# Where the routing weights are turned in two expert stages, and when GpSimd begins to split weights

## The chip, the cores and the metric

The kernel runs on the eight cores of one Trainium2 chip. No core sends anything to another: core 2b and core 2b+1 hold the two halves of the tokens of batch entry b and do the same program on different data. A time is the device time of the slowest core, in microseconds (us). Each core has TensorE (PE: matmuls; PEld is its weight load), VectorE (DVE), ScalarE (ACT), GpSimd (POOL) and SyncE (SP, which issues the loads). The engines run on their own and wait for one another by semaphores.

## The reference

Two transformer layers, each an attention and a feed-forward step with adaptive layer norms. The change touches only the two feed-forward steps, which are mixtures of experts (shapes are per batch entry or per core where given):

```python
# layer 0, 4x512 tokens, D = 128: 8 experts of width 256 and a shared one
scores  = softmax(xt @ gate_w.T)
_, indices = top_k(scores + gate_bias, 2)
combine = (one_hot(indices, 8) * take_along_axis(scores, indices)[..., None]).sum(axis=1)
for e in range(8):
    y = y + (silu(xt @ w1[e].T) * (xt @ w3[e].T)) @ w2[e].T * combine[:, e:e + 1]
out = y + mlp(xt, sw1, sw2, sw3)

# layer 1, 64 experts of width 64 and a shared one of width 256
scores  = sigmoid(xf @ router_w.T)                  # grouped top 8 of 64, see choose() below
combine = zeros((T, 64)).at[arange(T)[:, None], tidx].add(tw)
for e in range(64):
    routed += combine[:, e][:, None] * (relu(xf @ up_w[e]) ** 2 @ down_w[e])
out = routed + relu(xf @ shared_up_w) ** 2 @ shared_down_w
```

## The kernel before

Both expert stages keep features on the partitions and tokens on the columns. A *unit* is 128 rows of expert width. Every matmul is done as products of values that are split into a rounded part (`_hi`) and the rest (`_lo`).

**The weights of the combination.** `Router.project` makes the logits, `choose` works out on DVE which experts a token goes to and with what weight, and leaves the weights in the tile `r_stack` with tokens on the partitions (its last two instructions are lines 1441 and 1443, each of which adds one to the semaphore `stacked`). `turn` transposes `r_stack` on PE (line 1360) into a PSUM bank, after a wait for `stacked`. `copy_turned` copies that to the tile `m_CT` (line 1366: ACT in layer 0, DVE in layer 1) and raises `ready`. Only with `m_CT` can PE multiply the combination of an expert: a matmul with `select` spreads one expert's weights over all partitions (line 1540 in layer 0, line 1669 in layer 1).

**Layer 0, `add_gated_moe`**: 18 units, the first two (`NSH`) of the shared expert. For unit u, PE makes A(u) with three products (lines 1480 to 1482), then B3(u) with three, then for every second routed unit a combination, then `lower(u - 3)` with three products. ACT makes silu of A(u) and the rounded hidden values (`m_hid_hi`, line 1555). DVE multiplies B3(u) by the silu (`m_scaled`, line 1593; for the two shared units directly `m_hidden`, line 1587), takes the rest after rounding (`m_hid_lo`, line 1578), and multiplies by the combination (`m_hidden`, line 1598). DVE does all of `choose` before its first product. GpSimd meanwhile splits the up weights of layer 1: nine pieces, each a cast (`up_hi<-raw`, line 1856) and a subtraction (`up_lo<-raw,up_hi`, line 1865), as the loads issued by SP land; then it makes three diagonals for the next layer norm. `mod_next.multiply` on PE (after unit 4) and `mod_next.finish` on DVE (after unit 6) work out the modulation of layer 1 in between.

**Layer 1, `add_squared_moe`**: 34 units in 17 steps m of two. `raise_up(m)` makes six products on PE, ACT keeps the relu (line 1690) and later squares it (line 1694). After all 17 steps PE turns the weights, does six idle products (`keep_clock`, line 67, results unused), waits for `ready`, and goes through the closing loop: `combine(m + 1)`, then `lower(m)` (line 1652), while DVE multiplies C(m) by the squares (`m_hidden`, line 1715). `early` says after which step ACT squares which earlier one.

The order of each engine's work is the order in which the code is written; nothing is scheduled by a planner.

Of the kernel before, what the change touches and what calls it, by code (L numbers as in the profile page):

```python
# [43 lines left out]
NSH = 2  # L44
# [1443 lines left out]
def add_gated_moe(nc, ps, xP, h, h_hi, h_lo, gate_w, bias, gate, w_hi, w_lo, down_hi, down_lo, down_last, select, mod_next, spread, k, start):  # L1488

    with ExitStack() as ctx:
        sb = lambda n, s, d=F32: ctx.enter_context(nc.sbuf_tensor(f"m0_{n}", s, d))
        sem = lambda n: nc.alloc_semaphore(f"m0_{n}")
        OUT = ps[:, 0, :]
        A, B3, C = (lambda u: ps[:, 1 + u % 2, :]), (lambda u: ps[:, 3 + u % 2, :]), (lambda u: ps[:, 5 + u // 2 % 2, :])
        CT = sb("CT", [P, T], F32R)
        acts, scaled, hidden = (sb(n, [P, 2, T]) for n in ("acts", "scaled", "hidden"))
        hid_hi, hid_lo = (sb(n, [P, LAG, T], F32R) for n in ("hid_hi", "hid_lo"))  # L1500
        up_ready, up3_ready, comb_ready, act_ready = sem("up"), sem("up3"), sem("cb"), sem("act")
        gated, hidden_ready, hi_ready, lo_ready, down_done = sem("gt"), sem("hid"), sem("hhi"), sem("hlo"), sem("dn")
        router = Router(nc, ctx, "r0", False, T, h, gate_w, bias, CT, ps[:, 7, :], k)
        split = SplitInput(nc, "m0", h, h_hi, h_lo)
        mod_next = mod_next(ctx, ps[:, 7, :])
        block = ctx.enter_context(nc.Block())

        @block.sync
        def _(sp):
            start["sync"](sp)  # L1510

        @block.tensor
        def _(pe):
            def lower(u):
                if u == NU0 - 1:
                    for half in range(2):
                        tokens = slice(half * TQ, (half + 1) * TQ)
                        pe.wait_ge(hidden_ready, NU0 + half)
                        pe.matmul(OUT[:, tokens], down_last, hidden[:, u % 2, tokens], start=False, stop=True, skip_group_check=True).then_inc(down_done, 1)
                    return  # L1520
                pe.wait_ge(hi_ready, u + 1)
                lower_products(pe, OUT, down_hi[:, u, :], down_lo[:, u, :], hid_hi[:, u % LAG, :], hid_lo[:, u % LAG, :], lo_ready, u + 1,
                               u == 0, False).then_inc(down_done, 1)

            router.project(pe)
            for u in range(NU0):
                wait_past(pe, act_ready, u - 1)
                if u == 0:
                    first_products(pe, A(0), w_hi[:, 0, 0, :], w_lo[:, 0, 0, :], split).then_inc(up_ready, 1)
                else:  # L1530
                    three_products(pe, A(u), w_hi[:, u, 0, :], w_lo[:, u, 0, :], h_hi[:], h_lo[:]).then_inc(up_ready, 1)
                wait_past(pe, gated, u - 1)
                three_products(pe, B3(u), w_hi[:, u, 1, :], w_lo[:, u, 1, :], h_hi[:], h_lo[:]).then_inc(up3_ready, 1)
                if u == NSH - 1:
                    router.turn(pe)
                if u == NSH:
                    pe.wait_ge(router.ready, 1)
                if u >= NSH and u % 2 == 0:
                    wait_past(pe, hidden_ready, u - 2)
                    pe.matmul(C(u), select[:, (u - NSH) // 2, :], CT[:], start=True, stop=True).then_inc(comb_ready, 1)  # L1540
                if u >= LAG:
                    lower(u - LAG)
                if u == NSH + 2:
                    mod_next.multiply(pe)
                if u == NU0 - 2:
                    spread.rows(pe, ps[:, 7, :])
            for u in range(NU0 - LAG, NU0):
                lower(u)

        @block.scalar  # L1550
        def _(act):
            def round_hidden(u):
                act.wait_ge(hidden_ready, u + 1)
                wait_past(act, down_done, u - LAG + 1)
                act.copy(hid_hi[:, u % LAG, :], hidden[:, u % 2, :]).then_inc(hi_ready, 1)  # L1555

            split.round(act)
            router.activate(act)
            for u in range(NU0):
                if u == NSH:  # L1560
                    router.copy_turned(act)
                if u == NSH + 1:
                    mod_next.silu(act)
                act.wait_ge(up_ready, u + 1)
                wait_past(act, gated, u - 1)
                act.activation(acts[:, u % 2, :], A(u), ACT.Silu).then_inc(act_ready, 1)
                if u > 0:
                    round_hidden(u - 1)
                if u == NU0 - 2:
                    spread.keep(act, ps[:, 7, :])  # L1570
            load_table(act, k, ACT.Sqrt)

        @block.vector
        def _(ve):
            def split_hidden(u):
                ve.wait_ge(hi_ready, u + 1)
                wait_past(ve, down_done, u - LAG + 1)
                ve.tensor_tensor(hid_lo[:, u % LAG, :], hidden[:, u % 2, :], hid_hi[:, u % LAG, :].bitcast(F32), ALU.subtract).then_inc(lo_ready, 1)  # L1578

            split.subtract(ve)  # L1580
            router.choose(ve)
            for u in range(NU0):
                ve.wait_ge(act_ready, u + 1)
                ve.wait_ge(up3_ready, u + 1)
                if u < NSH:
                    wait_past(ve, hi_ready, u - 1)
                    ve.tensor_tensor(hidden[:, u % 2, :], B3(u), acts[:, u % 2, :], ALU.mult).then_inc(gated, 1)
                    ve.wait_ge(gated, u + 1)
                    ve.sem_inc(hidden_ready, 1)
                    if u > 0:  # L1590
                        split_hidden(u - 1)
                    continue
                ve.tensor_tensor(scaled[:, u % 2, :], B3(u), acts[:, u % 2, :], ALU.mult).then_inc(gated, 1)
                split_hidden(u - 1)
                ve.wait_ge(comb_ready, (u - NSH) // 2 + 1)
                ve.wait_ge(gated, u + 1)
                for tokens in ((slice(0, T),) if u < NU0 - 1 else (slice(0, TQ), slice(TQ, T))):
                    ve.tensor_tensor(hidden[:, u % 2, tokens], C(u)[:, tokens], scaled[:, u % 2, tokens], ALU.mult).then_inc(hidden_ready, 1)  # L1598
                if u == NSH + 4:
                    mod_next.finish(ve)  # L1600
        @block.gpsimd
        def _(pool):
            router.zero(pool)
            start["gpsimd"](pool)
            pool.wait_ge(mod_next.ready, 1)
            spread.diagonals(pool)

        def add_experts(ve, x_ready):
            for half in range(2):
                tokens = slice(half * TQ, (half + 1) * TQ)  # L1610
                ve.wait_ge(down_done, NU0 + half)
                ve.scalar_tensor_tensor(out=xP[:, tokens], in0=OUT[:, tokens], scalar=gate, in1=xP[:, tokens], op0=ALU.mult, op1=ALU.add).then_inc(x_ready, 1)

        return add_experts


def add_squared_moe(nc, ps, xP, h, h_hi, h_lo, gate_w, bias, gate, w_hi, w_lo, down, down_loaded, select, k, out):

    STEPS = NU1 // 2
    with ExitStack() as ctx:  # L1620
# [21 lines left out]
        def _(pe):  # L1642
# [30 lines left out]
            for m in range(STEPS):  # L1673
                raise_up(m)
                if m == 5:
                    lower(0)
            router.turn(pe)
            keep_clock(pe, k, C(2), 6)
            pe.wait_ge(router.ready, 1)
            combine(1)  # L1680
            for m in range(1, STEPS):
                if m + 1 < STEPS:
                    combine(m + 1)
                lower(m)

        @block.scalar
        def _(act):
            def keep(m):
                act.wait_ge(up_ready, m + 1)
                act.activation(acts[:, m, :], A(m), ACT.Relu).then_inc(act_ready, 1)  # L1690

            def square(m):
                act.wait_ge(act_ready, m + 1)
                act.activation(acts[:, m, :], acts[:, m, :], ACT.Square).then_inc(squared, 1)

            split.round(act)
            router.activate(act)
            early = {1: 0, 14: 1}
            for m in range(STEPS):
                keep(m)  # L1700
                if m in early:
                    square(early[m])
            for m in range(len(early), STEPS):
                square(m)
# [371 lines left out]
```

## Time and profile before

| | us |
|---|---|
| median of 3 runs | 278.37 |
| the 3 runs | 277.85, 278.37, 281.79 |
| the profiled execution's own time | 279.33 |
| span of its slowest core, core 1 | 277.5 |
| spans of the other cores | 275.2 to 276.5 |
| PE busy in core 1's span | 249.2 (90%) |
| DVE, ACT, POOL busy | 174.9, 145.6, 131.0 |

The span runs from a core's first instruction to its last. All moments below are counted from the start of the span of the core that is named; where none is named it is core 1. In rows of a timeline the first number is the start, the second how long the instruction (or the run of equal ones, xN) took, and in square brackets stands how long the engine had been idle before it and which instruction ended that.

### The profile page before, as it was taken

To read this page: it belongs to the slowest core of one execution; us is meant where nothing else is said; L and a number is where in the kernel's file an instruction comes from. 1 tells how busy PE (TensorE), PEld (TensorE's weight loads), DVE (VectorE), ACT (ScalarE), POOL (GpSimd) and SP (SyncE) were. 2 spreads that over 40 slices of the span, in tenths; PEclk is the share of its full clock that TensorE was granted. 3 is DMA by queue.
4 is the path that set the end of the run, shared out by engine and by line. 5 is a ranking of instruction groups with operands and counts; after the bars stand their busy time and mean duration, and the time that the engine had idled before them with its cause. 6 is when DMAs were issued, how large, how long until landed. Compare 5 with 4: busy or idle time off the path is not lost. (4 is left out here: it accounts for less than half of the span.)

```text
span 277.5 us, 4835 instructions; the slowest of 8 cores (275.2 to 277.5 us)
## 1 busy us (share of the span) xinstructions
PE 249.2 (90%) x1671; PEld 188.9 (68%) x1671; DVE 174.9 (63%) x421; ACT 145.6 (52%) x272; POOL 131.0 (47%) x192
## 2 busy tenths in 40 slices
PE   1599788899999869999978999999999999799996
PEld 1435654556556548888855677789989885599894
DVE  0528564675521689999985696878768562571663
ACT  4530363445483455545634856765646556578900
POOL 9523979768951059960062278548866400000000
PEclk9999999999999999999999999999999999999999
DMA  6575041402200043200010800000000000000000
GB/s 118 162 187 167 6 148 41 150 4 78 78 7 2 0 151 93 81 0 1 2 38 30 293 1 0 1 2 0 2 2 2 0 2 0 2 0 2 1 0 19
DMA packets 6055, 13.02 MB, mean 47 GB/s; under 512 B 1808, under 2 KB 3472, under 8 KB 5904
## 3 DMA queue, kind: packets, MB, share of 16 engines
q1 hardware_dynamic: 6032, 12.72, 15.5%
q8 instruction: 13, 0.21, 0.3%
q14 instruction: 10, 0.08, 0.1%
HBM read 12.59 MB, written 0.13 MB: 46 GB/s over the span
## 5 line engine op out<-in xcount | busy, mean ns | idle before, releaser
L614 ACT ACTIVATE cau_pT<-ps 128x512 f32<-128x512 f32 (+1 forms) x48 | 24.4, 528 | 29.7 <-PE ps L508 29.3
L672 DVE TENSOR_REDUCE cau_negmax<-ps 128x2 f32<-128x256 f32 (+3 forms) x32 | 25.6, 821 | 12.0 <-PE ps L484 11.8
L1186 DVE CUSTOM_DVE_ANT_0 ps<-ps,rel_diag 128x512 f32<-128x512 f32 x32 | 22.3, 700 | 15.4 <-PE ps L900 14.0
L1090 ACT ACTIVATE rel_probs<-ps,rel_negmax 128x512 f32<-128x512 f32 x32 | 21.9, 689 | 11.7 <-DVE rel_negmax L1186 11.2
L1865 POOL TENSOR_TENSOR up_lo<-raw,up_hi 128x512 fp32r<-128x512 f32 (+1 forms) x18 | 24.1, 1340 | 1.4
L1095 ACT COPY rel_pT<-ps 128x512 f32<-128x512 f32 x31 | 18.1, 583 | 11.8 <-PE ps L981 11.8
L1480 PE MATMUL ps<-h_hi,up_hi 128*128 128x512 f32 (+1 forms) x68 | 23.6, 346 | 0.0
L1482 PE MATMUL ps<-h_hi,up_lo 128*128 128x512 f32 (+1 forms) x68 | 23.0, 338 | 0.0
L1481 PE MATMUL ps<-h_lo,up_hi 128*128 128x512 f32 (+1 forms) x68 | 23.0, 338 | 0.0
L67 PE MATMUL ps<-idle 128*128 128x256 bf16 x130 | 18.5, 273 | 1.6 <-DVE ln_modulated L342 1.2
L981 PE MATMUL ps<-const,rel_probs 128*128 128x128 f32 x128 | 19.2, 274 | 0.1
L1555 ACT CAST m_hid_hi<-m_hidden 128x512 fp32r<-128x512 f32 x17 | 10.6, 621 | 13.6 <-DVE m_hidden L1598 11.1
L1652 PE MATMUL ps<-m_hidden,down 128*128 128x256 f32 x64 | 16.7, 383 | 0.6 <-DVE m_hidden L1715 0.6
L946 PE MATMUL ps<-pe,rel_g 128*128 128x132 f32 x128 | 17.2, 276 | 0.0
L981 PEld LDWEIGHTS ps<-const,rel_probs 128*128 128x128 f32 x128 | 14.6, 140 | 2.1 <-issue 0.5
L946 PEld LDWEIGHTS ps<-pe,rel_g 128*128 128x128 f32 x128 | 15.6, 190 | 0.2
L67 PEld LDWEIGHTS ps<-idle 128*128 128x128 bf16 x130 | 12.2, 99 | 4.8 <-DVE ln_modulated L342 1.8
L1715 DVE TENSOR_TENSOR m_hidden<-ps,m_acts 128x512 f32<-128x512 f32 x16 | 11.0, 692 | 6.9 <-PE ps L1669 5.6
L1856 POOL CAST up_hi<-raw 128x512 fp32r<-128x512 f32 (+1 forms) x18 | 11.9, 659 | 5.2 <-DMA raw<-in_up 3.6
L1340 POOL MEMSET r_stack<- 128x512 f32 (+1 forms) x2 | 0.8, 418 | 28.3 <-POOLq L167 28.3
L1578 DVE TENSOR_TENSOR m_hid_lo<-m_hidden,m_hid_hi 128x512 fp32r<-128x512 f32 x17 | 13.4, 790 | 1.1
L1480 PEld LDWEIGHTS ps<-h_hi,up_hi 128*128 128x128 f32 x68 | 12.8, 189 | 1.3
(303 smaller groups left out, 675.9 us busy)
## 6 DMA issues: line engine op xcount, KB each, us to landing
raw<-in_up SPq DMA_DIRECT2D x8, 512.0 KB, 4.2
down<-in_down SPq DMA_DIRECT2D x1, 2176.0 KB, 9.5
wqk<-in_wqk SPq DMA_DIRECT2D x2, 512.0 KB, 6.1
raw<-in_down SPq DMA_DIRECT2D x2, 512.0 KB, 3.6
wmod<-in_wmod SPq DMA_DIRECT2D x2, 384.0 KB, 7.3
const_own<-in_own SPq DMA_DIRECT2D x1, 522.0 KB, 5.3
raw<-in_pe SPq DMA_DIRECT2D x1, 512.0 KB, 3.2
raw<-in_wp SPq DMA_DIRECT2D x1, 512.0 KB, 4.0
```

The source lines that it names most:

```text
L67: pe.matmul(bank[:, 0:TQ], k["idle"][:, 0:P], k["idle"], start=True, stop=True, skip_group_check=True)
L614: act.activation(pT[:, (g * HG + h) % NPT, kind * T:kind * T + w], exp_bank(n)[:, 0:w], ACT.Exp).then_inc(exp_ready, 1)
L672: ve.tensor_reduce(negmax[:, i, col:col + QW + 1:QW], ps[:, first:first + 2, 0:(i + 1) * P], AX_X, ALU.max, negate=True).then_inc(max_read ...
L946: mm = pe.matmul(DIAG[:, i, m * REG:(m + 1) * REG], g32[n % 3][:, lo:lo + P], pe_32[:, m, keys], start=True, stop=True, skip_group_check=True)
L981: tr = pe.transpose(bank[:, jj * TQ + i * P:jj * TQ + (i + 1) * P], probs[:, n % 2, i, j * P:(j + 1) * P], k["ident"])
L1090: act.activation(probs[:, n % 2, i, :], S(i), ACT.Exp, bias=negmax[:, n, i:i + 1], scale=-1.0).then_inc(exp_ready, 1)
L1095: act.copy(pT[:, n % NPT, 2 * half:2 * half + 2, :].rearrange("p j q -> p (j q)"), TURN).then_inc(copied, 1)
L1186: ve.tensor_tensor_reduce(S(i), S(i), diag_of(n, i), -1.0, -NEG, ALU.add, ALU.min, negmax[:, n, i:i + 1]).then_inc(max_ready, 1)
L1480: pe.matmul(out, w_hi, h_hi, start=True, stop=False, skip_group_check=True)
L1481: pe.matmul(out, w_hi, h_lo, start=False, stop=False, skip_group_check=True)
L1482: return pe.matmul(out, w_lo, h_hi, start=False, stop=True, skip_group_check=True)
L1865: pool.tensor_tensor(parts[n][1][:, to], src, rounded.bitcast(F32), ALU.subtract).then_inc(raw_split, 1)
```

## The change

In layer 0 the turning of the weights moves on PE from after B3(1) to between A(2) and B3(2), and GpSimd waits for `stacked` before its first split. In layer 1 the turning moves from after step 16 to after step 13; the first two combinations move from after the turning to between step 15 and step 16; the six idle products go; and ACT squares steps 1 and 2 after steps 7 and 11, and step 3 after step 14, where it squared only step 1 after step 14.

```diff
@@ add_gated_moe, tensor
                 else:
                     three_products(pe, A(u), w_hi[:, u, 0, :], w_lo[:, u, 0, :], h_hi[:], h_lo[:]).then_inc(up_ready, 1)
+                if u == NSH:
+                    router.turn(pe)
                 wait_past(pe, gated, u - 1)
                 three_products(pe, B3(u), w_hi[:, u, 1, :], w_lo[:, u, 1, :], h_hi[:], h_lo[:]).then_inc(up3_ready, 1)
-                if u == NSH - 1:
-                    router.turn(pe)
                 if u == NSH:
                     pe.wait_ge(router.ready, 1)
@@ add_gated_moe, gpsimd
             router.zero(pool)
+            pool.wait_ge(router.stacked, 2)
             start["gpsimd"](pool)
@@ add_squared_moe, tensor
                 raise_up(m)
                 if m == 5:
                     lower(0)
-            router.turn(pe)
-            keep_clock(pe, k, C(2), 6)
-            pe.wait_ge(router.ready, 1)
-            combine(1)
+                if m == STEPS - 4:
+                    router.turn(pe)
+                if m == STEPS - 2:
+                    pe.wait_ge(router.ready, 1)
+                    combine(1)
+                    combine(2)
             for m in range(1, STEPS):
-                if m + 1 < STEPS:
+                if 2 < m + 1 < STEPS:
                     combine(m + 1)
                 lower(m)
@@ add_squared_moe, scalar
-            early = {1: 0, 14: 1}
+            early = {1: 0, 7: 1, 11: 2, 14: 3}
```

PE in layer 0, around the turning (line 1360). A(2) waits for `m0_act` (the silu of unit 0), B3(2) for `m0_gt` (DVE's product of unit 0), the turning for `r0_stacked`:

```order
 L1481 MATMUL ps<-h_lo,up_hi 128x512
 L1482 MATMUL ps<-h_hi,up_lo 128x512
+L1480 MATMUL ps<-h_hi,up_hi 128x512 [waits m0_act]
+L1481 MATMUL ps<-h_lo,up_hi 128x512
+L1482 MATMUL ps<-h_hi,up_lo 128x512
 L1360 MATMUL ps<-const,r_stack 128x128 [waits r0_stacked]
 L1360 MATMUL ps<-const,r_stack 128x128 x3
-L1480 MATMUL ps<-h_hi,up_hi 128x512 [waits m0_act]
-L1481 MATMUL ps<-h_lo,up_hi 128x512
-L1482 MATMUL ps<-h_hi,up_lo 128x512
 L1480 MATMUL ps<-h_hi,up_hi 128x512 [waits m0_gt]
 L1481 MATMUL ps<-h_lo,up_hi 128x512
```

The three products of A(2) now come ahead of the wait for `r0_stacked`; B3(2) still follows the turning.

PE in layer 1 before, from the last three products of step 16 into the closing loop:

```order
L1480 MATMUL ps<-h_hi,up_hi 128x256
L1481 MATMUL ps<-h_lo,up_hi 128x256
L1482 MATMUL ps<-h_hi,up_lo 128x256
L1360 MATMUL ps<-const,r_stack 128x128 x2
L67 MATMUL ps<-idle 128x256 x6
L1669 MATMUL ps<-m_CT,select 128x256 x4
L1652 MATMUL ps<-m_hidden,down 128x256 x2
```

And with the change, from the last three products of step 15 to the first `lower` of the closing loop (line numbers are one higher; the two turning matmuls stand two steps further up):

```order
L1480 MATMUL ps<-h_hi,up_hi 128x256
L1481 MATMUL ps<-h_lo,up_hi 128x256
L1482 MATMUL ps<-h_hi,up_lo 128x256
L1670 MATMUL ps<-m_CT,select 128x256 x4
L1480 MATMUL ps<-h_hi,up_hi 128x256
L1481 MATMUL ps<-h_lo,up_hi 128x256
L1482 MATMUL ps<-h_hi,up_lo 128x256
L1480 MATMUL ps<-h_hi,up_hi 128x256
L1481 MATMUL ps<-h_lo,up_hi 128x256
L1482 MATMUL ps<-h_hi,up_lo 128x256
L1653 MATMUL ps<-m_hidden,down 128x256 x2
L1670 MATMUL ps<-m_CT,select 128x256 x2
```

The four matmuls of the first two combinations now have step 16's six products between them and the first `lower`, which waits for DVE's product of the first combination.

## Rows read from the trace of the kernel before

**Rows 1.** Spans and granted TensorE clock of the cores

```profile
core 1: 277.5 us, clock 1.000
...
core 5: 276.2 us, clock 1.000
```

**Rows 2.** Timeline of core 1, all engines, around layer 0's turning

```profile
100.02 0.61 POOL L1856 CAST up_hi<-raw 128x512 fp32r<-128x512 f32 x1 [3.58 <-DMA raw<-in_up]
...
100.08 0.59 DVE L1407 SCALAR_TENSOR_TENSOR r_comb<-r_rep,r_score 128x32 f32<-128x32 f32 x1
...
100.71 1.30 POOL L1865 TENSOR_TENSOR up_lo<-raw,up_hi 128x512 fp32r<-128x512 f32 x1
...
100.92 1.13 DVE L1443 TENSOR_TENSOR r_stack<-r_comb,r_stack 128x32 fp32r<-128x32 f32 x1
...
102.11 0.66 PE L1360 MATMUL ps<-const,r_stack 128*128 128x128 f32 x4 [2.26 <-DVE r_stack L1443]
...
102.87 0.69 DVE L1587 TENSOR_TENSOR m_hidden<-ps,m_acts 128x512 f32<-128x512 f32 x1 [0.21 <-DVE m_hidden L1587]
...
103.28 0.58 ACT L1366 CAST m_CT<-ps 128x512 fp32r<-128x512 f32 x1
...
103.99 0.41 PE L1540 MATMUL ps<-m_CT,select 128*128 128x512 f32 x1
```

**Rows 3.** Timeline of core 5, the same place, VectorE and GpSimd

```profile
99.13 0.19 DVE L1407 SCALAR_TENSOR_TENSOR r_comb<-r_rep,r_score 128x32 f32<-128x32 f32 x1
...
99.57 0.19 DVE L1443 TENSOR_TENSOR r_stack<-r_comb,r_stack 128x32 fp32r<-128x32 f32 x1
...
100.45 0.61 POOL L1856 CAST up_hi<-raw 128x512 fp32r<-128x512 f32 x1 [4.97 <-DMA raw<-in_up]
...
100.58 0.69 DVE L1587 TENSOR_TENSOR m_hidden<-ps,m_acts 128x512 f32<-128x512 f32 x1 [0.21 <-DVE m_hidden L1587]
...
101.41 1.58 DVE L1578 TENSOR_TENSOR m_hid_lo<-m_hidden,m_hid_hi 128x512 fp32r<-128x512 f32 x1
```

**Rows 4.** Timeline of core 2, the same place, GpSimd and VectorE

```profile
100.31 0.61 POOL L1856 CAST up_hi<-raw 128x512 fp32r<-128x512 f32 x1 [4.68 <-DMA raw<-in_up]
...
100.74 0.69 DVE L1587 TENSOR_TENSOR m_hidden<-ps,m_acts 128x512 f32<-128x512 f32 x1 [0.21 <-DVE m_hidden L1587]
...
101.58 1.27 DVE L1578 TENSOR_TENSOR m_hid_lo<-m_hidden,m_hid_hi 128x512 fp32r<-128x512 f32 x1
```

**Rows 5.** VectorE timelines of cores 1, 5, 2: their last routed products in layer 0

```profile
139.30 0.75 DVE L1598 TENSOR_TENSOR m_hidden<-ps,m_scaled 128x256 f32<-128x256 f32 x2
...
138.00 0.75 DVE L1598 TENSOR_TENSOR m_hidden<-ps,m_scaled 128x256 f32<-128x256 f32 x2
...
137.86 0.75 DVE L1598 TENSOR_TENSOR m_hidden<-ps,m_scaled 128x256 f32<-128x256 f32 x2
```

**Rows 6.** Core 1 in windows: PE, PEld, DVE, ACT, POOL busy; PEclk; DMA; GB/s

```profile
117.00:124.00 7.00, 7.00 (x32) 5.81 (x31) 6.75 (x13) 2.85 (x5) 5.18 (x7) 1.00 0.00 0
...
257.20:274.90 17.70, 17.66 (x92) 15.33 (x92) 10.22 (x15) 6.36 (x13) 0.00 (x0) 1.00 0.00 0
```

**Rows 7.** TensorE timeline of core 1, end of layer 1's up products

```profile
254.92 0.38 PE L1360 MATMUL ps<-const,r_stack 128*128 128x128 f32 x2
...
255.82 0.74 PE L1669 MATMUL ps<-m_CT,select 128*128 128x256 f32 x4
...
257.19 1.13 PE L1652 MATMUL ps<-m_hidden,down 128*128 128x256 f32 x4 [0.63 <-DVE m_hidden L1715]
```

**Rows 8.** VectorE timeline of core 1, the same place

```profile
255.34 0.42 DVE L1366 CAST m_CT<-ps 128x256 fp32r<-128x256 f32 x1 [6.32 <-PE ps L1360]
...
256.44 1.29 DVE L1715 TENSOR_TENSOR m_hidden<-ps,m_acts 128x512 f32<-128x512 f32 x2 [0.67 <-PE ps L1669]
```

**Rows 9.** ScalarE timeline of core 1: the squares after the last relu

```profile
255.65 7.90 ACT L1694 ACTIVATE m_acts<-m_acts 128x512 f32<-128x512 f32 x15
```

**Rows 10.** Chain that ended last on core 1: start, duration, step

```profile
254.96 0.12 PE ps L1482
```

## The prediction

> **What bounds the kernel now.** I read the spans of the cores first, then the chain that ended last, then the timelines at the two places that the diff touches, and last the same place on other cores. Core 1 is the slowest with 277.5 us, all of it at the full granted clock [rows 1]. The chain runs through PE from the start of layer 1's expert stage to the end, one product after another, 0.12 us for a 128x256 product [rows 10]. In the closing loop PE is busy 17.66 of 17.70 us [rows 6], so whatever lets that loop start earlier ends the kernel earlier. Layer 0's expert loop is bound by PE too: 7.00 of 7.00 us busy, with 32 products of 512 columns, 0.22 us each [rows 6]; but DVE is busy 6.75 of those 7.00, so it is a close second, and that matters below.
>
> Two waits of PE stand out. In layer 0 PE is idle for 2.26 us before it turns the weights, until DVE's last router instruction has written `r_stack` [rows 2]. In layer 1 the turning begins at 254.92, and the first `lower` of the closing loop at 257.19 [rows 7]: 2.27 us in which PE does little that is needed, and at the end waits for DVE's first product.
>
> **Layer 0, GpSimd's wait.** On core 1 the first split begins at 100.02, while DVE still chooses. DVE's `r_comb` instruction then takes 0.59 us and the last one on `r_stack` 1.13 us; the latter ends at 102.05, 0.04 after the split's subtraction ends at 102.01 [rows 2]. On core 5, where the load landed late and the first split began at 100.45, after the choice was done, the same two take 0.19 us each [rows 3]. So the overlap costs DVE 0.40 + 0.94 = 1.34 us on core 1. With GpSimd held until `stacked`, DVE ends the choice at 100.71 instead of 102.05. Everything behind it follows: its product of unit 1 begins at 101.53 instead of 102.87, and ScalarE's copy to `m_CT` (103.28) and PE's first combination (103.99) [rows 2] come 1.34 earlier, since they wait for the turning and for the rounding of DVE's product of unit 0. That is 102.65 for the combination.
>
> What is queued behind the new wait: GpSimd's nine splits and, behind them, three diagonals that PE needs only after unit 16. SP's further loads wait for pieces to be split, and GpSimd alone waits for those. The first piece moves from 100.02 to about 100.77 (PE too followed `stacked` by 0.06). Nobody else waits for that delay of 0.75 us, so I cost it at nothing; the cover is the rest of layer 0's loop behind the last split, in which GpSimd has nothing else to do; if that were shorter than 0.75 us, the shortfall would stand on PE's product of the diagonals.
>
> **Layer 0, the loop pays part of it back.** The displaced piece now meets DVE's loop, where `m_hid_lo` reads two tiles from SBUF. Cores 5 and 2 show that case already. From DVE's product of unit 1 to its last routed one, core 1 takes 139.30 - 102.87 = 36.43 us, core 5 138.00 - 100.58 = 37.42, core 2 137.86 - 100.74 = 37.12 [rows 2 to 5]. The first split begins 0.13 us before the product of unit 1 on core 5 and 0.43 before it on core 2, and the first `m_hid_lo` takes 1.58 and 1.27 us [rows 3, 4]: 0.30 us of lead is worth 0.31. With the change the lead would be 101.53 - 100.77 = 0.76, which continues that line to 37.12 - 0.33 = 36.79, a loss of 0.36 against core 1 now. The ends are 0 (the loop stays bound by PE) and 0.99 (core 5's). I take 0.36, because core 2 is the nearer row. Layer 0 then gains 1.34 - 0.36 = 0.98 us, between 0.35 and 1.34.
>
> The Trainium skill (SBUF — State Buffer, Who interferes with whom) says that a DVE instruction with two SBUF inputs and a GpSimd instruction that reads SBUF exclude each other, and that the later one waits until the first is over. The trace agrees where the two ends lie 0.04 us apart. Taken alone the rule speaks against this change: a later start of GpSimd removes no such meeting, it only chooses another DVE instruction to wait, and that result is the first rival.
>
> **Layer 0, A(2) ahead of the turning.** Three products of 0.22, 0.66 us, move into PE's wait. I cost it at nothing either way. PE turns at 100.77 as soon as `stacked` is there; B3(2) waits for DVE's product of unit 0, which follows `stacked` on DVE; and the first combination waits for ScalarE's copy. PE would reach that copy up to 0.66 us earlier and wait there instead. The bounds are 0 and 0.66 of gain; the upper one needs a copy that comes earlier than its own inputs allow, so it does not enter the range. A loss is excluded because A(2) needs only the silu of unit 0, done while PE now idles.
>
> **Layer 1.** Of the 2.27 us, PE needs two turning products, at most 0.12 each, and the four products of two combinations, 0.48: 0.72 together [rows 7, 10]. The rest, 1.55, is the most that can go, the six idle products among it. What is left of the wait: from the first combination's start to DVE's product 256.44 - 255.82 = 0.62, from there to `lower` 257.19 - 256.44 = 0.75 [rows 7, 8], 1.37 together. After the change the other work in that time is the combinations' 0.48 and step 16's six products, 0.72: 1.20. So 0.17 stays, and the gain is 1.55 - 0.17 = 1.38 us. The wait for `ready` costs nothing: from turning to combination it took 255.82 - 254.92 = 0.90 even behind the idle products, and now steps 14 and 15, twelve products, 1.44 us, lie over it. `r_stack` is ready long before: DVE had been idle 6.32 us when it copied [rows 8]. If that cover went, the 0.90 would stand on PE.
>
> The squares: 15 of them took 7.90 us, 0.53 each [rows 9]. Two more now fall among the up products. A relu has the same tile, so by the same 0.53 (an estimate) ScalarE has 0.72 - 0.53 = 0.19 us to spare per step and makes up for one square in three steps; they are put after steps 7, 11 and 14, and A has four buffers, which lets PE run ahead meanwhile. So nothing. They are also what lets DVE's first product start without a wait for ScalarE.
>
> **Sum.** 0.98 + 1.38 = 2.36 us. The profiled execution took 279.33, 1.83 more than its slowest core's span; it would take 276.97. It lies 0.96 above the median of the runs, 278.37, from which the sum gives 276.0. Core 1 would stay the slowest: 277.5 - 2.36 = 275.1, while core 5, whose loads land late anyway, gains only layer 1's part, 276.2 - 1.38 = 274.8.
>
> **Rivals.** (1) *The overlap is only moved.* The loop on DVE gives back all of layer 0's 1.34 us, as core 5 gives back 0.99 of it; or the slowest core of a run is one like cores 2 and 5, whose loads land late and which had nothing to gain. For it: DVE is busy 6.75 of 7.00 us there. Against it: core 2's loss is smaller. Then 1.38 stays, 277.0.
> (2) *Layer 1 does not follow.* The closing loop, begun earlier, meets squares that are not yet made, or PE waits in step 15 for `ready`. Against it: the covers of 1.44 and 0.19 above; for it only that ScalarE's squares used to follow the last relu in one row [rows 9]. Then layer 0's 0.98 stays, 277.4.
> (3) *Slower: layer 0's loop becomes bound by DVE.* Core 5's first `m_hid_lo` takes 1.58 against 0.69 for DVE's product of the same size [rows 3], 0.89 more. With the new start each of the nine pieces could meet DVE in that way: 8.0 us if nothing of it is there now, so up to 278.37 - 2.72 + 8.0 = 283.7. It decides once the loop grows by 1.34 + 1.38 = 2.72, 0.30 a piece, beyond what it pays now. Against it: cores 2 and 5 had a late start and grew by no more than 0.99.
>
> **How the numbers follow.** The forecast 0.64, rival 1 0.25, rival 2 0.07, rival 3 0.04. The range: from the lowest run less both ceilings, 277.85 - 2.89 = 275.0, to the profiled time less layer 1's part alone, 279.33 - 1.38 = 277.9; it takes in rivals 1 and 2 and leaves rival 3 out. About 2%, 5.6 us, is what a measurement of this kernel can tell from no change. Both ceilings together are half of that, so faster by more has 0.02, for a disturbed measurement; within 2% 0.95; slower by over 2% 0.03, most of rival 3.
>
> **What would show it.** In the changed kernel's timeline on every core: no split before `r_stack` is written; `r_comb` and the last router instruction at 0.19 each; PE's wait before the turning near 2.26 - 1.34 - 0.66 = 0.26 us, and a new one of up to 0.66 before the first combination; 36.4 to 37.4 us from DVE's product of unit 1 to its last; layer 1's first `lower` within 0.3 us of step 16's last product. Wrong would be: stretched router instructions with GpSimd silent; a loop above 37.5; PE waiting in step 15; DVE's products in the closing loop waiting for squares; a granted clock below 1.00 in the closing loop now that the six idle products are gone.

## The result

The changed kernel took 276.49 us (median of 20 runs) where the kernel before, timed beside it, took 279.56 (20 runs). The ratio of the runs without a disturbance is **0.9923, 95% interval 0.9903 to 0.9943**: 0.77%, or 2.1 us of 278.4, where 2.36 were forecast. The size of the gain depends on how it is taken: the medians are 3.07 us apart, the lowest runs (277.75 and 275.98) 1.77. The forecast of 276.0 is 0.5 us low and the range holds the result.

Two lengths split that gain by stage on every core. Layer 0's stage is counted from PE's first router product to DVE's first instruction on the layer's output, layer 1's from its first router product to the last such instruction. The attention between them took 99.77 to 99.88 us on all cores of all kernels here, so the change shows in the two stages alone. Core 6 of before, whose clock fell for a moment (last section), is left out of the layer 0 rows.

| us | before | after | gain |
|---|---|---|---|
| layer 1's stage, all cores | 33.80 to 33.83 | 32.29 to 32.32 | 1.50 |
| layer 0's stage, GpSimd splitting during the choice (before: 0, 1, 3, 4, 7) | mean 45.34 | - | |
| layer 0's stage, first split 0.75 us ahead of the product of unit 1 (after: 0, 1, 3, 4, 6, 7) | - | mean 44.38 | 0.96 |
| layer 0's stage, first load late (2 and 5 in both) | 44.64, 44.94 | 44.85, 44.69 | none |

The 0.96 is of one execution. In a second one of the changed kernel (`changed_again` below) the four cores with that lead and the full clock took 44.55 to 44.60 us, a gain of 0.76. What decides between the two is read in the part on the prediction.

### The profile after

Spans and granted clock of cores 1 and 2 ([rows 1]). The slowest is now core 2, not core 1:

```profile
core 1: 273.0 us, clock 1.000
core 2: 274.3 us, clock 1.000
```

Timeline of core 1 around layer 0's turning, all engines, and at the end its last routed product on DVE; these answer to [rows 2] and [rows 5]:

```profile
98.03 0.19 DVE L1407 SCALAR_TENSOR_TENSOR r_comb<-r_rep,r_score 128x32 f32<-128x32 f32 x1
...
98.47 0.19 DVE L1443 TENSOR_TENSOR r_stack<-r_comb,r_stack 128x32 fp32r<-128x32 f32 x1
...
98.72 0.42 PEld L1360 LDWEIGHTS ps<-const,r_stack 128*128 128x128 f32 x4 [0.43 <-DVE r_stack L1443]
...
98.73 0.61 POOL L1859 CAST up_hi<-raw 128x512 fp32r<-128x512 f32 x1 [4.35 <-DVE r_stack L1443]
...
99.42 1.29 POOL L1868 TENSOR_TENSOR up_lo<-raw,up_hi 128x512 fp32r<-128x512 f32 x1
...
99.48 0.69 DVE L1587 TENSOR_TENSOR m_hidden<-ps,m_acts 128x512 f32<-128x512 f32 x1 [0.21 <-DVE m_hidden L1587]
...
99.89 0.58 ACT L1366 CAST m_CT<-ps 128x512 fp32r<-128x512 f32 x1
...
100.32 0.94 DVE L1578 TENSOR_TENSOR m_hid_lo<-m_hidden,m_hid_hi 128x512 fp32r<-128x512 f32 x1
...
100.51 0.19 PEld L1540 LDWEIGHTS ps<-m_CT,select 128*128 128x128 f32 x1 [0.66 <-ACT m_CT L1366]
...
136.31 0.75 DVE L1598 TENSOR_TENSOR m_hidden<-ps,m_scaled 128x256 f32<-128x256 f32 x2
```

Both router instructions now take 0.19 us (before 0.59 and 1.13). The product of unit 1 begins 99.48 - 93.90 = 5.58 us after the stage's start, where it was 102.87 - 95.95 = 6.92: 1.34 earlier. GpSimd had waited 4.35 us, and what released it is DVE's `r_stack`, as the diff says. The first split starts 0.75 us ahead of the product of unit 1. In return the first `m_hid_lo` takes 0.94. The loop, from 99.48 to 136.31, is 36.83 us long where it was 36.43. PE's wait before the turning is 0.43 on its weight loads, and a new one of 0.66, on the weight loads too, stands before the first combination, for ScalarE's copy.

The same place on core 2, VectorE and GpSimd, and its last routed product; this answers to [rows 4] and [rows 5]:

```profile
99.27 0.19 DVE L1443 TENSOR_TENSOR r_stack<-r_comb,r_stack 128x32 fp32r<-128x32 f32 x1
...
100.06 0.61 POOL L1859 CAST up_hi<-raw 128x512 fp32r<-128x512 f32 x1 [4.88 <-DMA raw<-in_up]
...
100.28 0.69 DVE L1587 TENSOR_TENSOR m_hidden<-ps,m_acts 128x512 f32<-128x512 f32 x1 [0.21 <-DVE m_hidden L1587]
...
101.11 1.47 DVE L1578 TENSOR_TENSOR m_hid_lo<-m_hidden,m_hid_hi 128x512 fp32r<-128x512 f32 x1
...
137.61 0.75 DVE L1598 TENSOR_TENSOR m_hidden<-ps,m_scaled 128x256 f32<-128x256 f32 x2
```

Here the first load landed late. GpSimd was held by the DMA, not by the new wait, and had 0.22 us of lead. Its loop is 37.33 us long, against 37.12 in the execution before, where it had 0.43. Such a core gains nothing in layer 0.

TensorE in layer 1 on core 2, end of the up products; this answers to [rows 7]:

```profile
251.05 0.38 PE L1360 MATMUL ps<-const,r_stack 128*128 128x128 f32 x2
...
252.71 0.64 PE L1670 MATMUL ps<-m_CT,select 128*128 128x256 f32 x4
253.19 0.28 PE L1480 MATMUL ps<-h_hi,up_hi 128*128 128x256 f32 x1
...
253.97 1.13 PE L1653 MATMUL ps<-m_hidden,down 128*128 128x256 f32 x4
```

VectorE and ScalarE there (one row each; these answer to [rows 8] and [rows 9]), and the closing loop in one window (columns as in [rows 6]):

```profile
251.47 0.43 DVE L1366 CAST m_CT<-ps 128x256 fp32r<-128x256 f32 x1 [4.17 <-PE ps L1360]
253.23 1.29 DVE L1718 TENSOR_TENSOR m_hidden<-ps,m_acts 128x512 f32<-128x512 f32 x2 [1.33 <-PE ps L1670]
```

```profile
254.59 6.86 ACT L1697 ACTIVATE m_acts<-m_acts 128x512 f32<-128x512 f32 x13
```

```profile
253.90:271.70 17.80, 17.74 (x94) 15.34 (x92) 10.31 (x17) 7.35 (x14) 0.00 (x0) 1.00 0.00 0
```

The turning takes its two products at 251.05 and `m_CT` is done at 251.47 + 0.43 = 251.90, 0.81 before the first combination needs it. Step 16 fills the time until DVE's product, and the first `lower` at 253.97 shows no idle time before it. PE is busy 17.74 of the 17.80 us that follow, at the full granted clock, as it was with the idle products. 13 squares remain behind the relus, at 6.86 / 13 = 0.53 each.

### The profile page after: what moved, and what is told of

It reads as the page before. It is cut to its first block and busy times, and to the rows that moved or that the text cites. A ratio compares the mean times of both kernels' runs of the same rounds, so it can differ in the third digit from the quotient of the medians.

```text
span 274.3 us, 4823 instructions; the slowest of 8 cores (272.5 to 274.3 us)
## 1 busy us (share of the span) xinstructions
PE 250.1 (91%) x1665; PEld 188.1 (69%) x1665; DVE 174.9 (64%) x421; ACT 145.2 (53%) x272; POOL 131.6 (48%) x192
## 5 line engine op out<-in xcount | busy, mean ns | idle before, releaser
L1868 POOL TENSOR_TENSOR up_lo<-raw,up_hi 128x512 fp32r<-128x512 f32 (+1 forms) x18 | 23.1, 1283 | 1.4
L67 PE MATMUL ps<-idle 128*128 128x256 bf16 x124 | 17.6, 273 | 1.6 <-DVE ln_modulated L342 1.2
L1859 POOL CAST up_hi<-raw 128x512 fp32r<-128x512 f32 (+1 forms) x18 | 13.3, 737 | 6.5 <-DMA raw<-in_up 4.9
L1578 DVE TENSOR_TENSOR m_hid_lo<-m_hidden,m_hid_hi 128x512 fp32r<-128x512 f32 x17 | 14.5, 853 | 1.3
L67 PEld LDWEIGHTS ps<-idle 128*128 128x128 bf16 x124 | 11.6, 99 | 4.8 <-DVE ln_modulated L342 1.8
```

The lines of the kernel that those rows point to most:

```text
L67: pe.matmul(bank[:, 0:TQ], k["idle"][:, 0:P], k["idle"], start=True, stop=True, skip_group_check=True)
L1868: pool.tensor_tensor(parts[n][1][:, to], src, rounded.bitcast(F32), ALU.subtract).then_inc(raw_split, 1)
```

## The experiments

The first theory is the prediction's: layer 0 gains by the two unstretched router instructions less what the loop pays back, and layer 1 by the time PE had spent on idle products and on waiting. The rivals are that the overlap is only moved, that layer 1 does not follow, and that A(2) has a share of its own.

### One part at a time

**Layer 1 alone**: the kernel before with layer 1's half of the diff, which is the changed kernel with these lines undone:

```diff
-                if u == NSH:
-                    router.turn(pe)
                 wait_past(pe, gated, u - 1)
                 three_products(pe, B3(u), ...)
+                if u == NSH - 1:
+                    router.turn(pe)
...
-            pool.wait_ge(router.stacked, 2)
```

> Only layer 1's part of the change; layer 0 as before. The theory (each part gains by itself) expects layer 1's expert stage, from its first router product to the final DVE instruction, at 32.31 us as with the whole change, against 33.81 before, and layer 0's expert stage, from its first router product to its final DVE instruction, as before: 45.1 to 45.6 us on cores where the splits begin before the choice is done. The rival that the two parts need each other expects layer 1 above 32.6. Total: 1.5 us below the kernel before, ratio 0.9946.

Measured: 277.35 us, ratio 0.9941 [0.9909, 0.9973]. Layer 1's stage is 32.30 to 32.33 us on all cores; layer 0's is 44.97, 45.00, 45.14 and 45.65 on the cores whose choice is overlapped (7, 1, 0, 2), as before; core 5, overlapped too, took 46.78, as its clock fell (last section). Layer 1's half gives 1.50 us by itself and leaves layer 0 as it was: rival 2 falls.

**The wait alone**: the kernel before with only GpSimd's wait:

```diff
             router.zero(pool)
+            pool.wait_ge(router.stacked, 2)
             start["gpsimd"](pool)
```

> Only GpSimd's wait for the stacked weights; the turning in its old place, layer 1 as before. The theory expects DVE's two router instructions at 0.19 us each on all cores and layer 0's expert stage at 44.1 to 44.9 us, as with the whole change, 0.5 to 1.3 below the cores that had the overlap; layer 1 33.81. The rival that A(2) ahead of the turning does the work expects 45.1 or more. The rival that the loop gives all back expects 45.1 or more too, with a loop of 37.8 us from DVE's product of unit 1 to its last. Total: 0.3 to 1.0 us below the kernel before.

Measured: 278.17 us, ratio 0.999 [0.9969, 1.0011]. The total doesn't show the forecast gain of 0.3 to 1.0 us, and its interval, from 0.9 us faster to 0.3 slower, doesn't exclude it. The stage shows one: 44.57 to 44.59 us on cores 0, 1, 2, 3 and 7, 0.76 below the overlapped cores of before, layer 1 unchanged at 33.81 to 33.84. Core 4, whose clock fell, took 45.43. Cores 5 and 6, whose loads landed late, took 45.02 and 45.18, and nothing there could wait for `stacked`, which had long been raised. The slowest core, 2, had one of the short stages and had only begun it later than the others, at 96.06, where they began between 94.11 and 95.05. So 0.76 us per overlapped core need not reach the total: a total is one core's, and which core that is depends also on when its stage begins, and that moves from execution to execution (core 1's began at 95.95 before and at 93.90 after).

**The change without the wait**, so with A(2) ahead of the turning and layer 1's half:

```diff
-            pool.wait_ge(router.stacked, 2)
```

> The whole change without GpSimd's wait: A(2) still stands ahead of the turning, layer 1 changed. The theory expects that A(2)'s move alone earns nothing: layer 0's expert stage 45.1 to 45.6 us on cores whose splits begin early, PE's wait before the turning shorter by 0.66 and a new wait before the first combination; layer 1 32.31. The rival (A(2) fills the wait and its 0.66 us is saved) expects 44.5 to 44.9 on those cores. Total near that of the kernel with layer 1's part alone, within 0.3 us.

Measured: 277.03 us, ratio 0.9923 [0.9887, 0.996]. Layer 0 on the overlapped cores 0, 2 and 4 takes 45.03, 45.68 and 44.98 us, no better than with the kernel before (core 7, overlapped too, took 46.72, as its clock fell); layer 1's stage is 32.31. The ratio is that of the whole change, so the totals don't separate the kernel with the wait from the one without; the stages do. PE on core 0, the turning and the first combination:

```profile
98.54 1.13 DVE L1443 TENSOR_TENSOR r_stack<-r_comb,r_stack 128x32 fp32r<-128x32 f32 x1
...
99.73 0.66 PE L1360 MATMUL ps<-const,r_stack 128*128 128x128 f32 x4 [1.06 <-DVE r_stack L1443]
...
101.52 0.50 PE L1540 MATMUL ps<-m_CT,select 128*128 128x512 f32 x1 [0.23 <-ACT m_CT L1366]
```

DVE's last router instruction is at 1.13 us again. With A(2) out of the way PE waits 1.06 us for it, where core 1 had waited 2.26 [rows 2], and the stage is as long as it was: A(2) filled a wait on which nothing else hung.

**The change without A(2) ahead**:

```diff
-                if u == NSH:
-                    router.turn(pe)
                 wait_past(pe, gated, u - 1)
                 three_products(pe, B3(u), ...)
+                if u == NSH - 1:
+                    router.turn(pe)
```

> The whole change with the turning back after B3(1) in layer 0, so that A(2) follows it. The theory expects no difference from the whole change: layer 0's expert stage 44.1 to 44.9 us, PE waiting about 0.9 us before the turning and not before the first combination; layer 1 32.31; total within 0.3 us of the changed kernel, 2 us below the kernel before. The rival expects 0.4 to 0.66 us more in layer 0 (44.8 to 45.5).

Measured: 276.88 us, ratio 0.9934 [0.9906, 0.9962]. The cores with 0.75 us of lead (1, 3, 4, 6) take 44.32, 44.56, 44.57 and 44.56 us, the same as with the whole change. From the end of `stacked` to the first combination it is 101.01 - 99.07 = 1.94 us on core 1, and 100.52 - 98.66 = 1.86 with A(2) ahead. PE waits 0.90 us before the turning, as expected, and its weight loads still 0.18 before the first combination. Those 0.08 don't reach the end of the stage. Layer 0's gain is the wait's alone.

### What the loop pays back

**Splits of almost no width**: the changed kernel with only eight columns of each full piece of layer 1's up weights split; the splitting of the other columns is left out:

```diff
                     w = min(piece, hi - lo - c)
+                    if n == "up1" and w == piece:
+                        w = 8
```

> The changed kernel with GpSimd's full split pieces of layer 1's up weights cut to their first 8 columns (so the rest of those weights is left unsplit). The theory is that what layer 0's loop pays back is time in which DVE and the splits exclude each other: it expects every m_hid_lo of the loop at 0.69 us, the loop from DVE's product of unit 1 to its last routed one at 36.4 us or a little less, bound by PE, and layer 0's expert stage near 43.9 us, 0.6 below the changed kernel's common 44.56. The rival that the loop is bound by something else in its first half (ScalarE, the modulation on PE) expects 37.0 and 44.5 again.

Measured in one execution: layer 0's stage is 43.96 to 43.99 us on the six cores at the full clock, the loop 36.43 to 36.45. VectorE's groups on core 0 in layer 0's stage (count; busy us, mean ns; idle us before them and what ended most of it), and for comparison the second group in the changed kernel:

```profile
L1578 DVE TENSOR_TENSOR m_hid_lo<-m_hidden,m_hid_hi 128x512 fp32r<-128x512 f32 x17 | 11.6, 683 | 0.4
L1593 DVE TENSOR_TENSOR m_scaled<-ps,m_acts 128x512 f32<-128x512 f32 x16 | 11.0, 689 | 4.4 <-PE ps L1482 4.0
```

```profile
L1593 DVE TENSOR_TENSOR m_scaled<-ps,m_acts 128x512 f32<-128x512 f32 x16 | 10.9, 682 | 0.9 <-PE ps L1482 0.9
```

With GpSimd's reads nearly gone `m_hid_lo` is back at 683 ns and DVE waits 4.0 us for PE, 1.04 of them before the product of the last unit, so the loop's end is PE's. In the changed kernel DVE waits 0.9 us for PE, before the products of units 5 and 6 (0.77 and 0.17), and never after them: there the loop's end is DVE's. What the splits cost the changed kernel is thereby 44.55 - 43.97 = 0.6 us on most cores. The whole change kept 0.96 of a possible 45.34 - 43.97 = 1.37.

**Casts on ScalarE**: nothing is left out; ScalarE makes the nine casts, one behind each rounding from unit 3 on, and GpSimd only subtracts. GpSimd's wait is dropped, since its first subtraction follows a cast:

```diff
             router.activate(act)
+            casts = start["scalar"](act)
             for u in range(NU0):
...
                 if u > 0:
                     round_hidden(u - 1)
+                if u > NSH:
+                    next(casts, None)
...
-            pool.wait_ge(router.stacked, 2)
...
+                        pool.wait_ge(raw_hi, done)
```

> The changed kernel with the nine casts of the splits moved from GpSimd to ScalarE, one per unit of layer 0's loop from unit 3 on, each right after the rounding of the hidden values; GpSimd only subtracts, released by the cast, so its wait for the stacked weights falls away. Nothing is left out. The theory (DVE and GpSimd exclude each other; a subtraction that begins when m_hid_lo is over meets nothing) expects nearly all m_hid_lo at 0.69 us, the loop from DVE's product of unit 1 to its last routed one at 36.4 to 36.6 us, layer 0's expert stage at 43.9 to 44.2 us against the changed kernel's common 44.56, layer 1 32.31, in all 0.3 to 0.6 us below the changed kernel. The rival (ScalarE's extra 0.6 us per unit delays the silu or the rounding, or its wait for a load blocks both) expects a loop above 37.0 us and PE waiting for ScalarE.

Measured: 276.47 us, ratio 0.9868 [0.9809, 0.9927]. Beside it the changed kernel itself was timed again:

> The changed kernel itself, to stand beside the one with ScalarE's casts on the same chip: layer 0's expert stage 44.1 to 44.9 us, layer 1 32.31, ratio to the kernel before 0.992.

Measured: 277.04 us, ratio 0.9915 [0.9876, 0.9954]. The intervals overlap, so the total doesn't tell the two apart. The stage does: 43.96 to 44.00 us on the six cores at the full clock with the casts on ScalarE, 44.55 to 44.61 on cores 0, 3, 5, 6 and 7 of the changed kernel (cores 2 and 4, with late loads, 44.87 and 44.66; core 1, with a late load and a fallen clock, 45.28). One cast and its subtraction on core 0:

```profile
106.27 0.61 ACT L1880 CAST up_hi<-raw 128x512 fp32r<-128x512 f32 x1
106.40 0.69 DVE L1581 TENSOR_TENSOR m_hid_lo<-m_hidden,m_hid_hi 128x512 fp32r<-128x512 f32 x1
106.96 1.28 POOL L1894 TENSOR_TENSOR up_lo<-raw,up_hi 128x512 fp32r<-128x512 f32 x1 [0.67 <-ACT up_hi L1880]
```

The first instruction of the modulation that differs, `mod_sign` on DVE, on core 0 with the casts on ScalarE and then in the first profile of the changed kernel:

```profile
113.10 0.48 DVE L99 TENSOR_SCALAR mod_sign<-mod 128x2 f32<-128x2 f32 x1
```

```profile
113.20 1.16 DVE L99 TENSOR_SCALAR mod_sign<-mod 128x2 f32<-128x2 f32 x1
```

ScalarE takes 0.61 us for a cast, as GpSimd does, and the loop is at 36.43 to 36.48 us, PE's own length. The subtraction starts at 106.96, when most of `m_hid_lo` is over, and neither is stretched (1.28 and 0.69); one later `m_hid_lo` still is, 1.53 us at 114.63. From the product of unit 6 to that of unit 9 DVE takes 118.66 - 111.10 = 7.56 us where the changed kernel takes 119.91 - 110.86 = 9.05. Of the 1.49 only 0.40 are shorter `m_hid_lo`; 0.68 are `mod_sign` and another 0.40 a second small instruction of the modulation (0.56 to 0.16). DVE then waits for PE again, so 0.6 of the 1.49 shorten the stage. Two things changed together here, the engine of the casts and the moment of each subtraction; which of them did it wasn't tried.

### What each part of layer 1 is worth

**Squares late**: `early` as before, so that two more squares stand behind the last relu:

```diff
-            early = {1: 0, 7: 1, 11: 2, 14: 3}
+            early = {1: 0, 14: 1}
```

> The changed kernel with ScalarE's squares as before (only steps 0 and 1 early). The theory that the early squares are a condition of layer 1's gain expects DVE's product of step 2 to wait for its square until about 1.4 us after step 16's last up product, PE's second lower to wait about 1 us for it, and layer 1's expert stage at 33.3 us instead of 32.31. The rival that they are not needed expects 32.31.

Measured in one execution, 277.50 us: layer 1's stage 33.22 to 33.24 us, 0.92 more. Core 0:

```profile
255.74 1.29 DVE L1718 TENSOR_TENSOR m_hidden<-ps,m_acts 128x512 f32<-128x512 f32 x2 [1.21 <-ACT m_acts L1697]
...
256.49 1.13 PE L1653 MATMUL ps<-m_hidden,down 128*128 128x256 f32 x4 [0.54 <-DVE m_hidden L1718]
```

DVE's product of step 2 waits 1.21 us for ScalarE's square and PE's `lower` 0.54 for that, where about 1 was expected. The two squares are not a by-product: the combinations without them would have earned 0.6 of the 1.5.

**Combinations behind step 16** instead of ahead of it:

```diff
-                if m == STEPS - 2:
+                if m == STEPS - 1:
                     pe.wait_ge(router.ready, 1)
```

> The changed kernel with the first two combinations after step 16 instead of before it; the turning stays after step 13. The theory that step 16's products cover DVE's first product expects the first lower to wait 1.37 - 0.48 = 0.89 us and layer 1's expert stage at 33.2 us. The rival that the gain comes from the early turning and the missing idle products alone expects 32.31 to 32.5.

Measured in one execution, 277.35 us: 33.02 to 33.06 us, 0.72 more. Core 0:

```profile
252.49 0.62 PE L1670 MATMUL ps<-m_CT,select 128*128 128x256 f32 x4
252.99 1.29 DVE L1718 TENSOR_TENSOR m_hidden<-ps,m_acts 128x512 f32<-128x512 f32 x2 [2.04 <-PE ps L1670]
...
253.74 1.13 PE L1653 MATMUL ps<-m_hidden,down 128*128 128x256 f32 x4 [0.63 <-DVE m_hidden L1718]
```

Without step 16's products between them, `lower` waits 0.63 us for DVE, where 0.89 was expected. That DVE starts 252.99 - 252.49 = 0.50 after the first combination, not 0.62, matters below.

**Idle products put back**, six of them ahead of the combinations:

```diff
                 if m == STEPS - 2:
+                    keep_clock(pe, k, C(2), 6)
                     pe.wait_ge(router.ready, 1)
```

> The changed kernel with the six idle products put back, ahead of the wait for ready in step 15. The theory that PE bounds the stage from end to end expects their whole 0.66 us on top: layer 1's expert stage at 32.97 us. The rival that they are hidden, as PE would wait there anyway, expects 32.31. Granted clock 1.00 in both.

Measured in one execution, 277.08 us: 32.98 to 33.00 us, 0.68 more, and no wait. Core 0:

```profile
252.09 0.83 PE L67 MATMUL ps<-idle 128*128 128x256 bf16 x6
...
252.68 0.73 PE L1670 MATMUL ps<-m_CT,select 128*128 128x256 f32 x4
253.25 0.28 PE L1480 MATMUL ps<-h_hi,up_hi 128*128 128x256 f32 x1
...
254.02 1.13 PE L1653 MATMUL ps<-m_hidden,down 128*128 128x256 f32 x4
```

Six products that nobody uses cost 252.68 - 252.09 = 0.59 for themselves; the four products of the combinations behind them take 253.25 - 252.68 = 0.57 where they took 253.19 - 252.71 = 0.48 without. That doesn't make 0.68 of the 1.50 theirs: in the kernel before they filled a wait, as the copy to `m_CT` ended at 255.34 + 0.42 = 255.76 and the combination began at 255.82 [rows 7, 8]. The three runs of this part undo one part each and lose 0.92, 0.72 and 0.68, together more than the whole: the parts need each other, and no share of the 1.50 belongs to one alone.

## Why the prediction was right, and where it was not

**What bounds the kernel.** Right: layer 1's end is PE's, and what started the closing loop earlier (1.50 us) ended the kernel earlier. For layer 0's loop, "bound by PE too" held for core 1 before (36.43 us, as with splits of almost no width); after the change DVE ends the loop.

**Layer 0, GpSimd's wait.** Right in the mechanism: without the overlap the two router instructions take 0.19 us each, on all eight cores, the product of unit 1 comes the forecast 1.34 earlier, and the removal of the wait alone brings 1.13 back. By the Trainium skill (SBUF — State Buffer, Who interferes with whom) the later of two such instructions waits for the earlier; the trace agrees again after the change: the first `m_hid_lo` met a subtraction that ended at 99.42 + 1.29 = 100.71 and ended itself at 101.26, 0.55 later.

**The loop pays part of it back.** Core 1 lost 36.83 - 36.43 = 0.40 us against 0.36 forecast, and that closeness is luck: the step behind the number failed. The line of lead holds for the first `m_hid_lo`: 1.58 - (0.75 - 0.13) = 0.96, measured 0.94. But what that one loses doesn't reach the loop's end. DVE waits for PE before its product of unit 5, and that product begins 8.70 to 8.73 us after the one of unit 1 whether the first `m_hid_lo` took 0.94 us (core 0), 1.47 (core 2) or 0.69 (splits of almost no width). And at the same lead of 0.75 the loops are 36.58, 36.60 (cores 3, 7), 36.83 (core 1) and 37.03 to 37.05 (cores 0, 4, 6), a loss of 0.15 to 0.62.

What separates them is a tie. DVE's third `m_hid_lo` and GpSimd's third cast begin within 0.01 us of each other. Core 3, then core 0:

```profile
103.42 0.61 POOL L1859 CAST up_hi<-raw 128x512 fp32r<-128x512 f32 x1
103.42 1.15 DVE L1578 TENSOR_TENSOR m_hid_lo<-m_hidden,m_hid_hi 128x512 fp32r<-128x512 f32 x1
```

```profile
104.37 0.69 DVE L1578 TENSOR_TENSOR m_hid_lo<-m_hidden,m_hid_hi 128x512 fp32r<-128x512 f32 x1
104.37 1.16 POOL L1859 CAST up_hi<-raw 128x512 fp32r<-128x512 f32 x1
```

On core 3 DVE loses the tie, 0.46 us, and the loop is the shorter one: DVE still waits 0.33 us for PE before the product of unit 5, and the splits that follow run earlier. In all profiles with GpSimd's wait and full splits, 33 cores had this lead and the full clock. Where the third `m_hid_lo` took 1.15 us (6 cores) the loop is 36.57 to 36.60; where the third took 0.69 and the fifth 1.11 to 1.14 (7 cores) 36.79 to 36.83; where neither was stretched (20 cores) 37.03 to 37.09. A long `mod_sign` alone doesn't make the difference: it takes 0.47 to 0.48 us in the first two groups and 1.16 to 1.18 in the third, but in the kernel before cores 1 and 4 had it at 1.17 and 1.16 with loops of 36.42 and 36.44. This is read from the traces; no run set the tie.

**A(2) ahead of the turning at nothing.** Right in the stage: neither alone nor as the part left out did it move it. The step's reason was half wrong. The new wait of 0.66 before the first combination is there as forecast (on the weight loads; 0.23 on the products). The one before the turning is not the forecast 0.26: it is 0.43 on PE's weight loads and nothing on its products, since A(2), whose silu was to be done by then, had itself waited 0.35 for it.

**Layer 1: 1.38 forecast, 1.50 measured.** The step that failed is the term of 0.62 from the first combination's start to DVE's product. After the change it is 253.23 - 252.71 = 0.52, and the sum with the 0.74 to `lower` 1.26, of which the products fill 1.20: 0.06 are left, not 0.17. The trace of before shows where the 0.1 was. There the weights of the first combination were loaded only as it began (core 1, PE's weight loads):

```profile
255.82 0.19 PEld L1669 LDWEIGHTS ps<-m_CT,select 128*128 128x128 f32 x1
255.82 0.39 PE L1669 MATMUL ps<-m_CT,select 128*128 128x256 f32 x1
```

```profile
252.59 0.55 PEld L1670 LDWEIGHTS ps<-m_CT,select 128*128 128x128 f32 x4
```

After the change (core 2, the second row) the load begins 252.71 - 252.59 = 0.12 us ahead of its product, under step 15's last one. The 0.62 held a load that another neighbour hides. It is not the wait that matters but what stands in front: with the idle products put back nothing waits, but the load begins 0.03 us ahead, at 252.65, and DVE 253.28 - 252.68 = 0.60 after the combination.

**Core 1 stays the slowest.** Wrong. Core 2 is, with a late load and nothing to gain in layer 0: the second half of rival 1, for which 0.25 had been given. The total's 2.1 us lies between 0.96 + 1.50 = 2.46 (2.26 in the second execution), which an overlapped core gains, and the 1.50 of the others, as a maximum over both kinds would. Layer 0's share of the total is not shown by itself: the interval of the wait alone includes no gain, and without the wait the ratio is 0.9923 as well. The sum of 2.36 was made for one core, of one execution, and spoke for the maximum over eight of them.

**Rival 3** came in its condition and not in its price: DVE does end layer 0's loop, but no loop of a core at the full clock was over 37.7 us in any kernel, and none over 37.4 in the changed one. Nor did PE wait in step 15 of the changed kernel. The profile puts a wait of 0.92 us of DVE before the product of step 3, as before the change, down to a square (core 2, 255.43), but that square had ended at 252.68 + 0.62 = 253.30; the combination that the product needs began at 254.75. The granted clock stayed at 1.00 in the closing loop.

## What to carry to other kernels

When an engine is held back so that it no longer stretches another's instruction, look for what it will stretch next: here the wait freed 1.34 us on core 1, and the next meetings took 0.15 to 0.62 back, which handing the casts to an engine with time to spare avoided. Judge a meeting by where it falls: one ahead of a wait costs nothing, and a tie of 0.01 us can decide which it is. A duration between two events can hold a weight load that vanishes once other work stands in front (0.62 and 0.60 here, then 0.50 to 0.52), so take such terms from a place with the neighbours it will have. Where loads land early on some cores and late on others, work out the gain for each kind of core and take the maximum last.

## What the runs showed beside this

On some cores the granted clock fell for a few us just as layer 0's stage began. Windows of the changed kernel, second execution; core 1 first, core 0 after it, with columns as in [rows 6]:

```profile
97.00:99.00 2.00, 2.00 (x6) 1.53 (x5) 1.75 (x17) 1.73 (x3) 0.00 (x0) 0.50 0.99 297
99.00:101.00 2.00, 2.00 (x8) 1.55 (x7) 1.72 (x5) 1.05 (x2) 0.32 (x1) 0.66 0.40 154
```

```profile
97.00:99.00 2.00, 2.00 (x8) 1.05 (x7) 1.76 (x18) 1.49 (x3) 0.00 (x0) 1.00 0.79 258
```

Core 1's clock was 0.50 and 0.66 of full speed in windows in which PE was busy all the time; 0.50 is the level of 1.2 GHz. Core 0, at the same place in its program, stayed at 1.00. With the casts on ScalarE, where a late load does not confuse the comparison, the two cores with such a dip took 44.66 and 44.65 us and the others 43.96 to 44.00: 0.7 more, about as much as the change gains in layer 0. The clock fell on one or two cores in 7 of the 12 profiles, with the wait or without. In the kernel before (core 6) it cost little, 44.55: PE reached the turning more slowly and waited less for `stacked` there. Behind PE's long wait of the overlapped choice (core 5 of layer 1 alone, core 7 of the change without the wait; PE busy 0.52 and 0.94 of the 2.00 us ahead of the fall) it cost most, 46.78 and 46.72 against about 45.0. What chooses the core wasn't found.
